# Issuing the first small loads from ScalarE's queue instead of SyncE's

## The diff under test

Five transfers move from the head of SyncE's sequence to the head of ScalarE's, with the first weights in second place instead of fourth. SyncE begins with the context blocks. Destinations, semaphores and counts stay.

```diff
@@ block.sync
-            sp.dma_start(x0[:], t["x"]).then_inc(sig("x_loaded"), 16)
-            sp.dma_start(const[:, 0:EARLY], t["const"][:, 0:EARLY]).then_inc(sig("ident_loaded"), 16)
-            load(cols[:], "cols", "w0_loaded")
-            load(w0[:], "w0", "w0_loaded")
-            load(rows[:], "rows", "w0_loaded")
             view = t["ctx"].rearrange("(p t) d -> p t d", t=TILES)
             for c in range(CHUNKS + 1):
@@ block.scalar
             a = nc.scalar
-
+            act.dma_start(x0[:], t["x"]).then_inc(sig("x_loaded"), 16)
+            act.dma_start(w0[:], t["w0"]).then_inc(sig("w0_loaded"), 16)
+            act.dma_start(const[:, 0:EARLY], t["const"][:, 0:EARLY]).then_inc(sig("ident_loaded"), 16)
+            act.dma_start(cols[:], t["cols"]).then_inc(sig("w0_loaded"), 16)
+            act.dma_start(rows[:], t["rows"]).then_inc(sig("w0_loaded"), 16)
```

## The computation

```python
x = x + L0_xattn(ctx, ctx, _layernorm(x), ...)   # one head over 6272 context rows
x = x + L0_attn(_layernorm(x), ...)              # 8 heads over the 64 latents
x = x + L0_ffn(_layernorm(x), ...)               # rotary attention, 8 experts, top 2
x = x + L1_xattn(_layernorm(x), ctx, ctx, ...)   # 16 heads over 6272 context rows
x = x + L1_attn(_layernorm(x), ...)              # linear attention
x = x + L1_ffn(_layernorm(x), ...)               # 8 experts, top 2
```

## Where the time went without the edit

| | before |
|---|---|
| median of 3 runs | 317.77 us (316.4 to 318.31) |
| span of the profiled execution | 315.1 us |
| TensorE busy | 284.9 us (90%) |
| VectorE busy | 240.4 us (76%) |
| GpSimd busy | 177.7 us (56%) |
| ScalarE busy | 146.3 us (46%) |
| DMA | 11.25 MB, mean 36 GB/s |

### Profiler output for the unedited kernel

One profiled execution on the slowest core, in us unless ns is written; L12 is line 12 of the kernel. 1 busy time (PEld: TensorE's weight loads), 2 busy tenths in 40 slices (PEclk: granted clock), 3 DMA queues, 4 the chain that ended last, 5 costly groups with the idle time before them and its releaser, 6 DMA issues.

```text
span 315.1 us, 6730 instructions
## 1 busy us (share of the span) xinstructions
PE 284.9 (90%) x2215; PEld 194.5 (62%) x2215; DVE 240.4 (76%) x419; ACT 146.3 (46%) x293; POOL 177.7 (56%) x103
## 2 busy tenths in 40 slices
PE   3989899899996999988999989999987999959995
PEld 2746756454563777766777756776755866625393
DVE  4795353634499888899799999799998899994424
ACT  2775332311284565555565655555645566530230
POOL 1695710121321678886679886679886687861002
PEclk9999999998998899999999999999999999989999
DMA  5689910000000000000000000000000000000000
GB/s 167 217 273 351 360 29 3 0 2 0 0 0 2 0 3 0 0 0 1 2 0 0 0 2 0 2 1 0 0 0 3 0 2 0 0 0 0 0 2 4
DMA packets 4077, 11.25 MB, mean 36 GB/s; under 512 B 901, under 2 KB 1429, under 8 KB 3802
## 3 DMA queue, kind: packets, MB, share of 16 engines
q1 hardware_dynamic: 4058, 10.99, 10.5%
HBM read 10.95 MB, written 0.03 MB: 35 GB/s over the span
## 4 chain that ended last, share of the span: by engine, by line
PE 45%; DVE 14%; issue 7%; ACT 1%; DVEq 1%; POOL 1%; POOLq 0%; ACTq 0%
PE bank L1352 6%; DVE prob L664 5%; PE bank L1383 5%; PE bank L1385 5%; PE bank L1384 5%; PE bank L1426 5%; PE bank L1088 5%; PE bank L1427 5%; PE bank L1434 4%; DVE bank L657 4%; PE bank L1395 3%; DVE shiftcols L640 2%; PE bank L1573 1%; DVE cm L625 1%; PE bank L1533 1%
## 5 line engine op out<-in xcount | busy, mean ns | idle before, releaser
L904 POOL TENSOR_TENSOR acc<-acc,prob 128x1024 f32<-128x1024 f32 (+1 forms) x48 | 126.6, 2637 | 33.8 <-ACT prob L1017 33.1
L1016 ACT ACTIVATE prob<-bank 128x512 f16<-128x512 f32 (+1 forms) x100 | 59.4, 594 | 80.2 <-PE bank L1395 45.2
L664 DVE TENSOR_TENSOR prob<-prob 128x1024 f16<-128x1024 f32 (+1 forms) x52 | 74.4, 1433 | 0.2
L1017 ACT ACTIVATE prob<-bank 128x512 f32<-128x512 f32 (+1 forms) x100 | 59.8, 598 | 0.0
L625 DVE TENSOR_REDUCE cm<-bank 128x512 f32 (+1 forms) x84 | 54.0, 684 | 1.5 <-PE bank L1352 0.6
L1383 PE MATMUL bank<-qk_hi,ctxT_hi 128*128 128x256 f16 x196 | 53.8, 274 | 0.0
L1385 PE MATMUL bank<-qk_hi,ctxT_lo 128*128 128x256 f16 x196 | 53.6, 273 | 0.0
L1384 PE MATMUL bank<-qk_lo,ctxT_hi 128*128 128x256 f16 x196 | 53.6, 273 | 0.0
L1426 PE MATMUL bank<-prob,ctx_hi 128*128 128x256 f16 x196 | 46.9, 276 | 4.3 <-ACT prob L1017 4.1
L657 DVE TENSOR_TENSOR bank<-bank,shift 128x512 f32<-128x512 f32 (+1 forms) x61 | 41.0, 687 | 11.3 <-PE bank L1385 11.0
L1427 PE MATMUL bank<-prob,ctx_lo 128*128 128x256 f16 x196 | 46.8, 275 | 0.0
(11 more groups left out here) (328 smaller groups left out, 394.4 us busy)
## 6 DMA issues: line engine op xcount, KB each, us to landing
ctx<-in_ctx SPq DMA_DIRECT2D x4, 512.0 KB, 3.9
w<-in_w SPq DMA_DIRECT2D x2, 1024.0 KB
w<-in_ctx SPq DMA_DIRECT2D x2, 512.0 KB, 7.5
w<-in_w SPq DMA_DIRECT2D x3, 256.0 KB, 10.9
const<-in_const SPq DMA_DIRECT2D x1, 643.0 KB, 4.5
wv<-in_L_attn_Wv SPq DMA_DIRECT2D x1, 512.0 KB, 6.4
ew<-in_ew SPq DMA_DIRECT2D x1, 512.0 KB
w<-in_wq4t SPq DMA_DIRECT2D x1, 512.0 KB, 7.8
```

The costliest lines, as they stand in the source:

```text
L664: v.tensor_tensor(pl4[:, s, 0:width], P[:, s, 0:width], ph4[:, s, 0:width], ALU.subtract).then_inc(sig("prob4_lo"), 1)
L904: g.tensor_tensor(a, a, P[:, s, 0:width], ALU.add).then_inc(sig("acc4"), 1)
L1016: a.activation(ph4[:, s, at], bank[2 * s + j][:, 0:width], ACT.Exp, scale=SOFT)
L1017: a.activation(P[:, s, at], bank[2 * s + j][:, 0:width], ACT.Exp, scale=SOFT).then_inc(sig("prob4"), 1)
```

## On the chip

The kernel now needs 1.1% more time.

| | before | after |
|---|---|---|
| median of 7 runs each | 317.77 us (316.12 to 321.57) | 320.66 us (318.66 to 327.14) |
| ratio after / before | | 1.0109, 95% interval 1.0064 to 1.0154 |
| span of the profiled execution | 315.1 us, clock 0.984 | 319.8 us, clock 0.984 |

The change made the kernel slower by about 1.1%, 3.5 us of 317.77 us. The ratio leaves out the disturbed runs of both kernels, which the medians contain. The two profiled executions have the same mean granted clock, 0.984, and differ by 4.7 us.

A forecast was written before the change was run, and what follows sets the result against it. The start was taken as one TensorE chain, followed by GpSimd's gapless row of low halves. The weights group's delay, +1 to +3.4 us, likeliest +1.8, adds whole to the time before: 319.5 us, range 317.4 to 321.8.

The forecast's parts named there:

- The early context takes nothing off the chain: Kernel start, TensorE's wait and work up to the first transposes at 9.40 us: earlier context only fills a ScalarE wait.
- The weights group lands later: First weights, columns and rows, before at 5.26 us: landing delayed by +1 to +3.4 us, likeliest +1.8.
- the sharing at half the rate by bytes: Transfers at the start: 0.4 MB at half of 288 GB/s takes 2.8 us, landing at 6 to 8.7 us.
- the strongest way to a slowdown: Small descriptors served in turn with full context descriptors: landing after most of the 2 MB, near 9 us, time about 321.5.
- ScalarE's table load may stay in front of the issues: ScalarE's start, table load 0.73 to 2.01 us: if first, last issue ends near 4.5 us, landing 1.3 us late.
- The delay passes whole into the end: First stage: GpSimd's row of blocks has no slack, so all +1 to +3.4 us reach the end.

## Afterwards

### Why the prediction was right

The change moved five small loads to ScalarE's queue so that SyncE's could begin with the context. I forecast 319.5 us (317.4 to 321.8) against 317.77 before, with a small slowdown as the likeliest case and a chance of 0.19 for one of over 1%; measured were 320.66 us, ratio 1.0109 (95% interval 1.0064 to 1.0154), which lies on both sides of 1%. The main cause of the loss is that the first weights, columns and rows (the weights group) share the DMA engines with 2 MB of context, which is in flight on the other queue: TensorE's first matmul, which waits for them, starts at 9.65 us instead of 5.26. With the context held back until they had landed, on the same two queues, the first matmul started at 5.00 us and the ratio to before was 0.999 (0.9948 to 1.0032).

- **The early context takes nothing off the chain: right.** ScalarE copied context block 0 at 4.98 us instead of 7.48, and then waited 8.8 us, because TensorE works in program order and has the weights, the normed x and the queries ahead of the first transposes. The transposes came 4.1 us after the first matmul in both traces, before and after.
- **The weights group lands later: right in kind, its size too small.** I priced the delay at 1 to 3.4 us, likeliest 1.8; it was 4.39. The step that failed is the sharing at half the rate by bytes, which let the 0.4 MB group land between 6 and 8.7 us. Up to 5 us the small loads had got 0.04 of 1.04 MB, and from 5 to 8 us 0.34 of 1.22 MB: there the queues moved about as many packets (244 of context, 262 small), but of 3.6 KB against 1.3 KB. So the group came at the end of the whole 2.4 MB, at 9.65 us. By what rule the engines choose between the queues stays open: with 128 of the small packets taken away and the bytes left, the first matmul came 0.33 us earlier, where turns packet by packet had been priced at up to 1.3. The late landing itself is what I had written down as the strongest way to a slowdown, landing near 9 us with a time of 321.5, and should have taken as the likeliest case. That the time still came inside the range is in part luck: a delay of 4.39 us on 317.77 would make 322.2, above its end of 321.8; the median moved by 2.9 us, and the 3.5 us of the ratio lie just above the 3.4 that I had priced.
- **ScalarE's table load may stay in front of the issues: it did not, so this term was nought.** It ran behind them, at 3.69 us, and was over before block 0 was copied at 4.98 us. That the loads are issued by ScalarE costs nothing in itself: with the context held back the group landed at 5.00 us from ScalarE's queue, against 5.26 before, and with the small loads back on SyncE and four context blocks on ScalarE instead, the first matmul started at 9.70 us and the ratio was 1.0107 (1.0049 to 1.0164).
- **The delay passes whole into the end: right.** At an equal mean clock of 0.984 the spans are 315.1 and 319.8 us; the first matmul moved by 4.39 us, the first transposes by 4.38, the second stage by 4.7 and the store by 4.7; where the 0.3 us more come from stays open. The medians differ by 2.9 us and the ratio's interval stands for 2.0 to 4.9 us (0.64% and 1.54% of 317.77): runs of one kernel spread by some microseconds with their mean clock (the kernel before took 313.35 us at 1.000 and 316.52 at 0.989). On one chip and at a mean clock of 1.000, the kernel with four context blocks on ScalarE's queue and the small loads on SyncE's took 317.56 us and the kernel before 313.35 and 313.93 us.

The Trainium skill states in "DMA: Bandwidth & Descriptors", section "Issuing engines are not separate DMA queues", that transfers issued from several engines run on the same 16 DMA engines and interleave, and that a second issuer saves issue time only. The runs agree that the issuing engine makes no queue of its own speed: with the small loads issued by SyncE and the context by ScalarE the group landed at 9.70 us, against 9.65 the other way round.

### What to carry to other kernels

A load that the first instruction waits for should be first in the transfers as a whole, not first on its own queue: beside a second queue with 2 MB in flight, 0.4 MB landed 4.65 us later than alone (9.65 against 5.00 us). Before large loads are moved forward, look at whose wait ends last; if it is not theirs, hold them back until the small loads have landed, which here cost nothing (ratio 0.999, interval 0.9948 to 1.0032). A second issuing queue gave the small loads at its head no precedence: up to 5 us it moved 0.04 MB and the queue with the context 1.00.

### What the runs showed of the hardware that I had not expected

VectorE's small copies can be held until a running GpSimd instruction ends. With only one context block issued beside the small loads, the copy of the columns (128x64) took 1.66 us, from 7.25 to 8.91, and ended when GpSimd's remainder did (6.75 + 2.12 is 8.87); in the trace of the kernel before it took 0.17 us. In the kernel before, the cast of the queries took 0.82 us, from 9.96 to 10.78, beside GpSimd's remainder (8.61 to 10.74); with the context early and GpSimd idle at that time it took 0.20 us. Not every copy is held: in the kernel before, that of the transposed x out of a matmul bank took 0.21 us beside the same GpSimd instruction. The lines, three of before and one of after:

```profile
8.61 2.13 POOL L852 TENSOR_TENSOR ctx_lo<-ctx,ctx_hi 128x1024 f16<-128x1024 f32 x1 [4.24 <-ACT ctx_hi L944]
8.65 0.21 DVE L445 COPY xnT<-bank 128x64 f32<-128x64 f32 x1
...
9.96 0.82 DVE L448 CAST qk_hi<-qkf 128x64 f16<-128x64 f32 x1
```

```profile
14.35 0.20 DVE L443 CAST qk_hi<-qkf 128x64 f16<-128x64 f32 x1
```

So context that arrives earlier can lengthen the very chain that it waits for: with the one early block it was 5.39 us from the first matmul to the first transposes, with none in flight 4.13.

The Trainium skill, in "SBUF — State Buffer", section "Who interferes with whom", says that VectorE's copies and casts in some modes and GpSimd's instructions hold one pair of ports in turn, and that the later one waits for the whole instruction of the other. Both places agree: the held copy ends 0.04 us behind GpSimd's instruction, and so does the held cast.
